# The attention-weighted sum of a graph layer as three fp32r products in place of one fp32 product

### What does this kernel compute?

```python
def _L0_gnn_ref(feature, graph, weight, wq, wk):          # feature (64, 128, 512)
    output = jnp.einsum('bni,io->bno', feature, weight)
    q = jnp.einsum('bni,io->bno', feature, wq)
    k = jnp.einsum('bni,io->bno', feature, wk)
    alpha = jnp.einsum('bno,bmo->bnm', q, k)
    alpha = jnp.maximum(alpha, 0.0) * (graph != 0).astype(alpha.dtype)
    alpha = jax.nn.softmax(alpha, axis=1)
    return jnp.einsum('bnm,bmo->bno', alpha, output)
...
h = jnp.maximum(_layernorm(x, axis=-1), 0.0)
x = x + _L0_gnn_ref(h, adj, weight, wq, wk)
h = jnp.maximum(_layernorm(x, axis=-1), 0.0)
x = x + _L1_gnn_ref(h, adj, Wq, bq, Wk, bk, Wv, bv, Wo, bo)
```

### What does the change do?

The exponentials `alphaT` are split into a high part (ScalarE, a copy to fp32r) and a low part (VectorE, a subtraction). ScalarE now writes the scaled `hw` as a high part, and VectorE computes the low part from the PSUM bank, the reciprocal sums and the high part. The product becomes three fp32r matmuls that accumulate in the bank: high by high, high by low, low by high. The order of each engine's other work stays, and the buffer `hw`, which the preamble had also used for a transposed weight, is replaced there by half of `xs`.

```diff
@@ scalar engine
             def exp_alpha(n):
                 wait(act, alpha_max, n, 1, 1)
 ...
                 last.then_inc(alpha_exp, 1)
+                wait(act, alpha_exp, n, 1, 1)
+                nc.scalar.activation(alphaT_hi[:], alphaT[:], ACT.Copy).then_inc(alpha_hi_ready, 1)
             def scale_hw(n, b):
                 wait(act, alpha_ready, n, 1, 1)
                 wait(act, hw_done, n, 2, b + 1)
-                nc.scalar.activation(hw[:, b], banks[:, hw_bank[b]], ACT.Copy,
+                nc.scalar.activation(hw_hi[:, b], banks[:, hw_bank[b]], ACT.Copy,
                                      scale=alpha_rsum[:, b:b + 1]).then_inc(hw_ready, 1)
@@ vector engine
+            def alpha_lo(n):
+                wait(dve, alpha_hi_ready, n, 1, 1)
+                nc.vector.tensor_tensor(alphaT_lo[:], alphaT[:], alphaT_hi[:].bitcast(F32),
+                                        ALU.subtract).then_inc(alpha_split, 1)
+
+            def lo_hw(n, b):
+                wait(dve, alpha_ready, n, 1, 1)
+                wait(dve, hw_ready, n, 2, b + 1)
+                nc.vector.scalar_tensor_tensor(hw_lo[:, b], banks[:, hw_bank[b]], alpha_rsum[:, b:b + 1],
+                                               hw_hi[:, b].bitcast(F32), ALU.mult,
+                                               ALU.subtract).then_inc(hw_split, 1)
@@ vector engine, in step
                     alpha_sums(n)
+                    alpha_lo(n)
 ...
                 row_max(g, 6)
                 if more:
+                    lo_hw(n, 0)
+                    lo_hw(n, 1)
                     residual0(n, 1 - parity, 0)
                 mask_scores(g, parity, 7)
@@ tensor engine
             def alpha_hw(n, b):
-                wait(pe, hw_ready, n, 2, b + 1)
-                nc.tensor.matmul(banks[:, hw_bank[b]], alphaT[:, b], hw[:, b], start=True,
+                wait(pe, alpha_split, n, 1, 1)
+                wait(pe, hw_split, n, 2, b + 1)
+                nc.tensor.matmul(banks[:, hw_bank[b]], alphaT_hi[:, b], hw_hi[:, b], start=True, stop=False)
+                nc.tensor.matmul(banks[:, hw_bank[b]], alphaT_hi[:, b], hw_lo[:, b], start=False, stop=False)
+                nc.tensor.matmul(banks[:, hw_bank[b]], alphaT_lo[:, b], hw_hi[:, b], start=False,
                                  stop=True).then_inc(ao_done, 1)
```

More of the change, by code:

```diff
@@ L83, in graph_layers_kernel @@
         alphaT = sb("alphaT", [P, PAIR, P])
+        alphaT_hi = sb("alphaT_hi", [P, PAIR, P], F32R)
+        alphaT_lo = sb("alphaT_lo", [P, PAIR, P], F32R)
         alpha_nmax = sb("alpha_nmax", [P, PAIR])
@@ L86, in graph_layers_kernel @@
         alpha_rsum = sb("alpha_rsum", [P, PAIR])
-        hw = sb("hw", [P, PAIR, D])
+        hw_hi = sb("hw_hi", [P, PAIR, D], F32R)
+        hw_lo = sb("hw_lo", [P, PAIR, D], F32R)
         v = sb("v", [P, PAIR, D])
@@ L158, in graph_layers_kernel @@
         hw_ready = sem("hw_ready")
+        hw_split = sem("hw_split")
+        alpha_hi_ready = sem("alpha_hi_ready")
+        alpha_split = sem("alpha_split")
         ao_done = sem("ao_done")
@@ L191, in graph_layers_kernel @@
         wT = [[xn1[:, 0], xn1[:, 1], v[:, 0], v[:, 1]],
-              [hw[:, 0], hw[:, 1]] + [tT[:, 2 * k:2 * k + 2].rearrange("p c b n -> p (c b n)") for k in range(2)]]
+              [xs[:, 1, 0], xs[:, 1, 1]] + [tT[:, 2 * k:2 * k + 2].rearrange("p c b n -> p (c b n)") for k in range(2)]]
         stage = [probs[:].rearrange("p s h k -> p s (h k)"), probsT[:].rearrange("p s h k -> p s (h k)")]
@@ L598, in _ @@
             alpha_sums(0)
+            alpha_lo(0)
+            lo_hw(0, 0)
+            lo_hw(0, 1)
             residual0(0, 0, 0)
```

### Where does the old version spend its time?

How to read it: one execution, slowest core, us unless ns; L and a number is a source line. 1 busy time by engine, 2 the same in 40 slices (tenths; PEclk the granted TensorE clock), 3 DMA queues, 4 the chain that set the end, 5 groups by cost and what they waited for, 6 DMA issues and landing times.

```text
span 1561.4 us, 35283 instructions
## 1 busy us (share of the span) xinstructions
PE 1537.8 (98%) x13248; PEld 1353.2 (87%) x13248; DVE 1081.9 (69%) x2185; ACT 906.0 (58%) x3154; POOL 120.7 (8%) x103
## 2 busy tenths in 40 slices
PE   7899999999999999999999999999999999999998
PEld 4788889888889888899888899888898888898886
DVE  5577766767767667667777666777667677677665
ACT  5365556556556556556556556565565565565565
POOL 0000000000000000000000000000000000000000
PEclk9999999999999999999999999999999999999999
DMA  6001100000000000000000000000000010001000
GB/s 222 21 15 35 35 34 20 20 27 34 34 20 20 34 27 34 34 20 20 32 28 34 34 20 20 27 34 34 30 23 21 27 34 34 20 20 34 28 15 28
DMA packets 40269, 49.96 MB, mean 32 GB/s; under 512 B 3760, under 2 KB 20144, under 8 KB 40240
## 3 DMA queue, kind: packets, MB, share of 16 engines
q1 hardware_dynamic: 38512, 49.29, 9.2%
q10 hardware_dynamic: 1728, 0.27, 0.1%
HBM read 32.77 MB, written 16.78 MB: 32 GB/s over the span
## 4 chain that ended last, share of the span: by engine, by line
PE 98%; DMA 1%; DVE 1%; ACT 0%; issue 0%; POOL 0%; ACTq 0%; DVEq 0%
PE banks L690 12%; PE banks L691 12%; PE banks L692 12%; PE banks L679 11%; PE banks L680 11%; PE banks L678 11%; PE banks L831 8%; PE banks L803 5%; PE banks L842 4%; PE banks L734 4%; PE banks L702 4%; PE banks L749 3%; PE banks L875 0%; DMA probs<-in_L_gnn_wq 0%; PE banks L865 0%; DMA probsT<-in_L_gnn_Wq 0%
## 5 line engine op out<-in xcount | busy, mean ns | idle before, releaser
L361 ACT ACTIVATE probs<-probs,nmax 128x128 f32<-128x128 f32 x1024 | 396.6, 394 | 0.6 <-DVE nmax L545 0.6
L539 DVE SCALAR_TENSOR_TENSOR probs<-banks,mask_add 128x512 f32<-128x512 f32 x256 | 170.3, 686 | 103.2 <-PE banks L831 55.9
L361 ACT ACTIVATION_READ_ACCUMULATOR probs<-probs,nmax 128x1 f32 x1024 | 197.2, 193 | 0.0
L370 ACT ACTIVATE probsT<-banks 128x512 f32<-128x512 f32 x256 | 144.9, 594 | 80.1 <-PE banks L831 78.2
L553 DVE TENSOR_TENSOR probs<-probs,rsums 128x512 f32<-128x512 f32 x256 | 179.4, 701 | 8.7
L545 DVE TENSOR_REDUCE nmax<-probs 128x4 f32<-128x512 f32 x256 | 171.1, 679 | 0.0
L352 ACT ACTIVATE qT<-banks,bq 128x256 f32<-128x256 f32 x128 | 60.8, 475 | 176.0 <-PE banks L692 176.0
L831 PE MATMUL banks<-ident,probs 128*128 128x128 f32 x1024 | 151.8, 276 | 0.3 <-DVE probs L553 0.3
L266 POOL TENSOR_TENSOR rstd<-var_eps,minus_half 128x2 f32<-128x2 f32 x64 | 44.4, 694 | 1391.1 <-DVE var_eps L463 1391.1
L690 PE MATMUL banks<-hT_hi,wq_hi 128*128 128x256 f32 x512 | 150.3, 294 | 1.1 <-DVE hT_lo L527 1.1
L690 PE MATMUL banks<-hT_hi,m_hi 128*128 128x256 f32 x512 | 146.6, 286 | 1.4 <-DVE m_lo L581 1.4
(11 more groups left out here) (98 smaller groups left out, 3788.6 us busy)
## 6 DMA issues: line engine op xcount, KB each, us to landing
x_in_sb<-in_x SPq DMA_DIRECT2D x32, 512.0 KB, 3.3
out_x<-xs SPq DMA_DIRECT2D x32, 512.0 KB, 2.8
adj_sb<-in_adj SPq DMA_DIRECT2D x32, 128.0 KB, 2.1
adjT_sb<-in_adjT SPq DMA_DIRECT2D x32, 128.0 KB, 2.3
probs<-in_L_gnn_wq SPq DMA_DIRECT2D x1, 1024.0 KB, 6.0
probsT<-in_L_gnn_wk SPq DMA_DIRECT2D x1, 1024.0 KB, 8.6
probs<-in_L_gnn_weight SPq DMA_DIRECT2D x1, 1024.0 KB, 5.2
probsT<-in_L_gnn_Wq SPq DMA_DIRECT2D x1, 1024.0 KB, 5.5
```

The costliest lines, as they stand in the source:

```text
L361: last = nc.scalar.activation(probs[:, s, j], probs[:, s, j], ACT.Exp, bias=nmax[:, s, j:j + 1], accum_out=sums[:, s, j:j + 1])
L370: nc.scalar.activation(probsT[:, u % SLOTS].rearrange("p h q -> p (h q)"), banks[:, tr_bank[u]], ACT.Copy).then_inc(probsT_ready, 1)
L539: nc.vector.scalar_tensor_tensor(probs[:, s], banks[:, 0:HC, i * P:(i + 1) * P], SCALE, mask_b, ALU.mult, ALU.add).then_inc(score_masked, 1)
```

### How fast was the old version?

| what | value |
|---|---|
| time, median of 3 | 1564.44 us (1562.31 to 1564.83) |
| profiled execution: its own time, its span | 1563.17 us, 1561.4 us |
| PE (TensorE matmul) busy | 1537.8 us, 98% |
| DVE (VectorE) busy | 1081.9 us, 69% |
| ACT (ScalarE) busy | 906.0 us, 58% |
| chain that ended last | PE 98%; DMA 1%; DVE 1% |
| mean granted TensorE clock | 0.998 |

### Faster or slower?

The kernel now needs 0.78% more time.

The changed kernel takes 1576.19 us, median of 4 runs (1575.45 to 1577.14), against 1564.57 us before: the ratio, worked out from all runs, is 1.0078, 95% interval 1.006 to 1.0095. It is slower by 11.6 us.

The account below looks back on a forecast made before the run. TensorE was taken to bound the kernel. 31 steps times 0.5 us (15.5 us) plus about 1 us for the first pair, on 1564.4 us, gave about 1581; predicted 1580 us, range 1571 to 1587.

Parts of the forecast that it names:

- TensorE bounds the kernel, so its waits are paid in full: Whole kernel: TensorE carries 98% of the chain that ended last, with next to no idle time in a step.
- Three fp32r matmuls cost 0.70 us where the fp32 product cost 0.85: Each product on TensorE: three matmuls at 0.23 us spacing save 0.15 us; 64 products give 10 us.
- The split of alpha falls into idle time: Copy and subtraction for alpha fall where ScalarE and VectorE later sit idle; no time added.
- A step ends its products 0.5 us later, set by graph 1's chain, with the first product's wait hidden behind it: Second product waits for copy, low part (0.69 us) and weight load; it ends near 798.1 instead of 797.6.
- All later work shifts along unchanged, so 31 steps give 15.5 us: Rest of each step: later waits shift along with TensorE, so 31 steps times 0.5 us add 15.5 us.
- About 1 us for the first pair: Start of the kernel: the chain is exposed for the first pair too, adding about 1 us.
- The way to a faster time, the waits absorbed by the transposes: Shorter handover, wait absorbed by the four transposes between the products: 10 us saving stands, 1554 us; chance of faster 0.07.

### Why was the prediction right on the cause and too high in the size?

The main cause of the 11.6 us is a new wait of TensorE in every step. The second product (graph 1) now needs two operations in a row behind the projection of hw: ScalarE's high part (0.69 us), then VectorE's low part (0.75 us). Only 1.14 us of other matmuls lie between that projection and the product, 0.70 for the first product and 0.44 for four transposes. With the low parts left out and all three matmuls per product kept, the kernel took 1551.4 us in place of 1576.2. With VectorE still doing the same number of operations of that size, but later and waited for by nobody, it took 1553.1 us. So it is the wait, not the work or the matmuls. The wait, start of the kernel included, costs about 23 us: the changed kernel is 11.6 us above its runs of the kernel before, the one without low parts 11.6 us below.

- **TensorE bounds the kernel, so its waits are paid in full: right, but for a tenth.** The starts of the matmuls give waits of 0.45 us ahead of the first product and 0.37 ahead of the second. Without the low parts a regular step is 0.75 us shorter (46.88 against 47.63); the small rest is as much as the query and key projections, told below, give back. The share of TensorE in the chain that ended last fell from 98% to 93%, and VectorE's rose to 4%. The Trainium skill, page "Perfetto Trace Analysis", section "Optimization Strategy", advises to find the gaps between the slices of the most contended engine and the instruction that releases them. The traces here agree: TensorE's gaps ahead of the products, released by VectorE's low part, appear in the changed kernel and not in the kernel before, while its busy share is 98% in both.
- **Three fp32r matmuls cost 0.70 us where the fp32 product cost 0.85: right.** Without waits a product takes 0.71 us, and without low parts the time from the last matmul of the hw projection (graph 1) to the second matmul of the value projection falls by 0.29 us a step.
- **The split of alpha falls into idle time: right.** The kernel without low parts keeps it and is 11.6 us below the kernel before; no wait of TensorE in its trace is put down to it.
- **A step ends its products 0.5 us later, set by graph 1's chain, with the first product's wait hidden behind it: right.** Between the same two matmuls the mean over the steps is 3.16 us after and 2.62 before, 0.54 more. The low part took 0.75 us where 0.69 was put. With graph 0's low part alone taken away the kernel took 1579.3 us, no less than the 1576.2 with both; with graph 1's alone taken away, 1566.4 us.
- **All later work shifts along unchanged, so 31 steps give 15.5 us: this step failed.** A regular step grew from 47.28 us to 47.63, by 0.35 us and not by 0.54. About 0.2 us came back in the query and key projections of the next pair, which the change does not touch. In the kernel before, the timeline of that stretch has

```profile
806.48 0.36 PE L690 MATMUL banks<-hT_hi,wq_hi 128*128 128x256 f32 x1
...
812.21 0.28 PE L692 MATMUL banks<-hT_hi,wk_lo 128*128 128x256 f32 x1
```

and in the changed kernel

```profile
813.85 0.36 PE L716 MATMUL banks<-hT_hi,wq_hi 128*128 128x256 f32 x1
...
819.44 0.28 PE L718 MATMUL banks<-hT_hi,wk_lo 128*128 128x256 f32 x1
```

5.73 us against 5.59 for the same 48 matmuls (5.72 and 5.60 on average); the 24 that follow give a further 0.06. Of 30 such stretches all ran at the wider spacing before, and one after. What picks the spacing was not settled.

- **About 1 us for the first pair: close, but not the whole of the start.** The first pair's products ended 0.7 us later in the trace, and the value projection behind those of the second pair came 2.14 us later, more than a regular step adds. Part of that is the clock. In the table of windows below (window, length, busy us of PE, PEld, DVE, ACT and POOL, granted clock, DMA share, GB/s), before and then after, TensorE has idle time from 50 to 60 us in both, and in the changed kernel more of it; the mean granted clock is then 0.66 and 0.58 of its upper level of 2.4 GHz (the lower is 1.2), and from 60 to 70 us it is still 0.91 in the changed kernel. The transposes in front of the first pair's query and key projections started 0.59 us later (52.95 against 52.36), those behind them 1.48 us later (64.37 against 62.89): the same matmuls, first 0.21 us apart, come 0.12 us apart from 59.16 us on before and only from 61.89 us on after.

```profile
50.00:60.00 10.00, 6.57 (x32) 6.20 (x33) 6.21 (x14) 1.09 (x2) 2.97 (x3) 0.66 0.17 52
60.00:70.00 10.00, 10.00 (x109) 9.75 (x108) 5.44 (x8) 3.50 (x8) 0.77 (x1) 1.00 0.01 3
```

```profile
50.00:60.00 10.00, 5.97 (x27) 5.60 (x28) 6.19 (x15) 1.08 (x2) 2.37 (x3) 0.58 0.16 52
60.00:70.00 10.00, 10.00 (x101) 9.75 (x101) 4.54 (x5) 3.49 (x8) 1.35 (x1) 0.91 0.01 2
```

In sum, up to the value projection behind the last pair's products the traces give 2.14 us from the first two pairs and 30 further steps of 0.35 us, 12.6 us in all, where 16.5 had been forecast. The rest of the profiled executions, which are 14.0 us apart, adds 1.4 us; the medians differ by 11.6. Part of the nearness to the forecast is luck, as the slower start made up for some of what the shorter spacing gave back.

- **The way to a faster time, the waits absorbed by the transposes: did not come about.** Between the projection and the second product lie 1.14 us of matmuls, and copy, low part and hand-overs took 1.96 us in the step shown.

### What carries over to other kernels?

When an operand is split into high and low parts on two engines, count the chain behind its producer, copy plus subtraction plus hand-overs, against the matmul work that stands between producer and consumer. Here 1.96 us stood against 1.14, which turned a saving of 0.29 us a step into a loss. Of two products that wait one after the other, shorten the later chain first: removing the earlier wait alone gained nothing. Then the earlier wait counts by itself: with only the first product waiting, the kernel still took 15.0 us more than with no wait at all (1566.4 against 1551.4), some 3 us of it at the start of the kernel.

### What did the runs show of the hardware that was not expected?

The same 48 fp32r matmuls of 128x256 ran at one of two spacings, about 122 ns or 119 ns on average (120 or 117 ns without the first gap of a stretch, which is about 0.20 us in both). Within the kernel without low parts, in the same code, the spacing changed from one step to the next: of 30 stretches 14 were at the wider one; with VectorE's low parts formed later and unwaited for it was 13, with graph 0's low part alone 3, with graph 1's alone none. Two successive ones, the first matmul and the transpose that follows the stretch:

```profile
753.28 0.36 PE L712 MATMUL banks<-hT_hi,wq_hi 128*128 128x256 f32 x1
...
759.00 0.49 PE L724 MATMUL banks<-ident,xn 128*128 128x128 f32 x3
```

```profile
800.07 0.36 PE L712 MATMUL banks<-hT_hi,wq_hi 128*128 128x256 f32 x1
...
805.91 0.38 PE L724 MATMUL banks<-ident,xn 128*128 128x128 f32 x2
```

5.72 us and 5.84 us. With the 24 matmuls that follow, such a difference is worth about 0.19 us a step. A kernel with every step at the one spacing would differ by some 6 us from one at the other (an estimate, 30 steps of 0.19): half of what the whole change cost. Its cause stays open.
